# Signalling the end of the second attention per 128 tokens, and splitting four weight pieces by VectorE inside it

## What was changed

At the end of the second attention the first tile has a semaphore of its own (`pv_first`). Division, turn, copy, output product and the first statistics are signalled for each tile, and the tiles' output products lie in two banks of PSUM instead of one; for the last group the turned tiles do too. The two tiles of the second norm are signalled apart, and each is turned on its own. The high parts of pieces 9 to 12 are written by VectorE instead of ScalarE, and three of them are placed earlier in the order, among the items of the attention. The declarations of the semaphores `high_dve` and `pv_first` are left out here.

```diff
@@ -121,8 +121,9 @@
     other.k_rows other.k_high/0 other.k_low/0 other.k_high/1 late.attn/4 late.attn/5 other.k_norm other.k_low/1
     other.v_rows late.attn/6 set.split/9 other.k_turn/0 other.k_turn/1 late.attn/7 late.attn/8 late.attn/9
-    late.attn/10 late.attn/11 late.attn/12 late.attn/13 late.attn/14 late.attn/15 late.attn/16 late.attn/17
-    late.wo_first late.attn/18 set.split/10 set.split/11 late.wo late.no_norm set.split/12 late.z_norm late.z_turn
+    set.split/10 late.attn/10 late.attn/11 late.attn/12 set.split/11 late.attn/13 late.attn/14 set.split/12
+    late.attn/15 late.attn/16 late.attn/17
+    late.wo_first late.attn/18 late.wo late.no_norm late.z_norm late.z_turn
     late.route late.pick/0 late.gate_up/0 late.pick/1 late.gate_up/1 late.gate_up/2 late.gate_up/3 late.pick/2
...
@@ -144,6 +145,7 @@
 
 ORDER = steps(ORDER_TEXT)
+BY_VECTOR = 9
 SPLIT_ORDER = [step[1] for stream, step in ORDER if stream == SETUP and step[0] == "split"]
...
@@ -313,7 +315,8 @@
         SIM = [bank(0, SA), bank(0, SB_), bank(1, SA)]
         PV = [[bank(g, RS), bank(g, TR)] for g in range(GROUPS)]
-        OUT_TURN = bank(1, SB_)
+        OUT_TURN, LAST_TURN = bank(1, SB_), [bank(1, SB_), bank(1, SA)]
+        WO_PS = [bank(0, RS), bank(0, TR)]
         GATE_PS, UP_PS = [bank(0, SA), bank(0, SB_)], [bank(0, RS), bank(1, TR)]
...
@@ -322,6 +325,9 @@
         def one(src):
             return src[:, 0:SH]
+
+        def out_turn(g, t, q):
+            return LAST_TURN[t][:, q * P:(q + 1) * P] if g == GROUPS - 1 else both(OUT_TURN, q)[:, t * P:(t + 1) * P]
 
...
@@ -618,30 +625,32 @@
                            vc[:, g * HG:(g + 1) * HG, :].rearrange("p h d -> p (h d)"), start=True, stop=False)
                 for t in range(NT):
+                    if n == GROUP_END[g] and t > 0:
+                        last.then_inc(pv_first, 1)
                     for j in range(2):
                         last = mm(PV[g][t][:, h % HG * DV:(h % HG + 1) * DV], both(pr[:, n % SLOTS, :], j)[:, tile(t)],
                                   vt[:, 2 * kp + j, h, :], start=False, stop=(n == GROUP_END[g] and j == 1))
                 last.then_inc(pv_done, 1)
 
             def turn_group(g):
-                pe.wait_ge(arow_ready, g + 1)
                 if g > 0:
                     pe.wait_ge(aT_ready, g)
-                for q in range(PAIRS // GROUPS):
-                    for t in range(NT):
+                for t in range(NT):
+                    pe.wait_ge(arow_ready, g * NT + t + 1)
+                    for q in range(PAIRS // GROUPS):
                         at = (g * PAIRS // GROUPS + q) * P
-                        last = nc.tensor.transpose(both(OUT_TURN, q)[:, tile(t)], arow[:, t, at:at + P], ident)
-                last.then_inc(aT_psum, 1)
+                        last = nc.tensor.transpose(out_turn(g, t, q), arow[:, t, at:at + P], ident)
+                    last.then_inc(aT_psum, 1)
 
             def output_product(g):
 
-                pe.wait_ge(aT_ready, g + 1)
                 n = PAIRS // GROUPS
                 for t in range(NT):
+                    pe.wait_ge(aT_ready, 1 + (t + 1 if g == GROUPS - 1 else 0))
                     for q in range(g * n, (g + 1) * n):
-                        last = mm(bank(0, TR)[:, tile(t)], aT[:, q, tile(t)], W("Wo", q), start=(t + q == 0),
-                                  stop=(t == NT - 1 and q == PAIRS - 1))
-                return last
+                        last = mm(WO_PS[t][:, 0:P], aT[:, q, tile(t)], W("Wo", q), start=(q == 0), stop=(q == PAIRS - 1))
+                    if g == GROUPS - 1:
+                        last.then_inc(prod_psum[LATE], 1)
 
...
@@ -683,10 +692,12 @@
                 elif name == "wo":
                     turn_group(1)
-                    output_product(1).then_inc(prod_psum[LATE], 1)
+                    output_product(1)
                 elif name == "z_turn":
-                    pe.wait_ge(nrm_ready[LATE], 1)
-                    turn(bank(1, TR), nrm[:, LATE, :]).then_inc(nrmT_psum[LATE], 1)
+                    for t in range(NT):
+                        pe.wait_ge(nrm_ready[LATE], t + 1)
+                        last = nc.tensor.transpose(bank(1, TR)[:, tile(t)], nrm[:, LATE, tile(t)], ident)
+                    last.then_inc(nrmT_psum[LATE], 1)
                 elif name == "route":
...
@@ -763,7 +774,7 @@
                     act.wait_ge(kcf_ready, 1)
                     copy(kc16[:, :, 0:D1], kcf.rearrange("p (h d) -> p h d", d=D1)).then_inc(kc_high, 1)
-                elif name == "split":
+                elif name == "split" and piece < BY_VECTOR:
 
...
@@ -838,9 +849,15 @@
 
             def out_turned(g):
-                act.wait_ge(aT_psum, g + 1)
                 n = PAIRS // GROUPS
-                copy(aT[:, g * n:(g + 1) * n, :].rearrange("p q s -> p (q s)"), OUT_TURN).then_inc(aT_ready, 1)
+                if g < GROUPS - 1:
+                    act.wait_ge(aT_psum, (g + 1) * NT)
+                    copy(aT[:, g * n:(g + 1) * n, :].rearrange("p q s -> p (q s)"), OUT_TURN).then_inc(aT_ready, 1)
+                    return
+                for t in range(NT):
+                    act.wait_ge(aT_psum, g * NT + t + 1)
+                    copy(aT[:, g * n:(g + 1) * n, tile(t)], LAST_TURN[t][:, 0:n * P].rearrange("p (q s) -> p q s", s=P))\
+                        .then_inc(aT_ready, 1)
 
...
@@ -945,7 +962,10 @@
 
                     nm, _, _, _ = PIECES[piece]
-                    pool.wait_ge(high_done, 1 + SPLIT_ORDER.index(piece))
+                    if piece < BY_VECTOR:
+                        pool.wait_ge(high_done, 1 + SPLIT_ORDER.index(piece))
+                    else:
+                        pool.wait_ge(high_dve, 1 + piece - BY_VECTOR)
                     if nm in ("Wk", "Wv"):
...
@@ -1107,6 +1127,11 @@
                     dve.wait_ge(ctx1_psum, KEYS1_TURNED)
                     v.tensor_copy(kc[:, :, :].rearrange("p h k -> p (h k)"), bank(1, SA).bitcast(F16)).then_inc(kc_ready, 1)
+                elif name == "split" and piece >= BY_VECTOR:
+
+                    dve.wait_ge(slab_in[IN_G], 16)
+                    dve.wait_ge(low_done_g, piece - FIRST_G)
+                    v.tensor_scalar(piece16(piece, 0), W(PIECES[piece][0]), WS, None, ALU.mult).then_inc(high_dve, 1)
                 elif name == "shift":
...
@@ -1122,6 +1147,10 @@
                     last = v.bn_stats(stat[:, s, t, :], src[:, tile(t)])
                 then(last)
+                spread(s, twice)
+
+            def spread(s, twice=False):
+
                 for t in range(NT):
...
@@ -1276,25 +1305,35 @@
                 if name == "attn" and k - LAG in GROUP_END:
                     g = GROUP_END.index(k - LAG)
-                    dve.wait_ge(pv_done, GROUP_END[g])
                     heads_of = [PV[g][t][:, 0:HG * DV].rearrange("p (h d) -> p h d", d=DV) for t in range(NT)]
                     for t in range(NT):
-                        last = v.reciprocal(den[:, g, t, :], heads_of[t][:, :, D1])
+                        if t == 0:
+                            dve.wait_ge(pv_first, g + 1)
+                        else:
+                            dve.wait_ge(pv_done, GROUP_END[g])
+                        then(v.reciprocal(den[:, g, t, :], heads_of[t][:, :, D1]))
+                        v.tensor_tensor(heads(arow[:, t, g * HG * D1:(g + 1) * HG * D1]), heads_of[t][:, :, 0:D1],
+                                        den[:, g, t, :].unsqueeze(2).broadcast_to([P, HG, D1]), ALU.mult)\
+                            .then_inc(arow_ready, 1)
+                elif name == "wo":
+                    for t in range(NT):
+                        dve.wait_ge(prod_psum[LATE], t + 1)
+                        last = v.bn_stats(stat[:, LATE, t, :], WO_PS[t][:, 0:P])
                     then(last)
-                    for t in range(NT):
-                        last = v.tensor_tensor(heads(arow[:, t, g * HG * D1:(g + 1) * HG * D1]), heads_of[t][:, :, 0:D1],
-                                               den[:, g, t, :].unsqueeze(2).broadcast_to([P, HG, D1]), ALU.mult)
-                    last.then_inc(arow_ready, 1)
-                elif name == "wo":
-                    dve.wait_ge(prod_psum[LATE], 1)
-                    stats(LATE, bank(0, TR))
-                    centre_gain(LATE, bank(0, TR), row["lno_w"])
+                    spread(LATE)
+                    for t in range(NT):
+                        last = v.scalar_tensor_tensor(nrm[:, LATE, tile(t)], WO_PS[t][:, 0:P], mv[:, LATE, t, 0:1],
+                                                      row["lno_w"], ALU.subtract, ALU.mult)
+                    then(last)
                 elif name == "no_norm":
                     dve.wait_ge(lno_ready, 1)
                     add_normalised(LATE, 1, o_base[:, :])
                     stats(LATE, X[:, LATE, :])
                 elif name == "z_norm":
-                    normalise(LATE, 2, X[:, LATE, :])
```

(7 more changed lines are left out.)

## The computation

```python
def _L1_xattn_ref(x, latents, mask, ...):        # DIM 128, 8 heads of 64
    x, latents = layer_norm(x, ...), layer_norm(latents, ...)
    q = latents @ Wq
    k, v = jnp.split(jnp.concatenate([x, latents], axis=1) @ Wkv, 2, axis=-1)
    ...
    q, k = l2norm(q) * q_scale, l2norm(k) * k_scale
    attn = jax.nn.softmax(masked(q @ k.T * 8.0))
    out = (attn @ v).transpose(0, 2, 1, 3).reshape(b, m, 512)
    return layer_norm(out @ Wo, ln_o_w, ln_o_b)

def _L1_ffn_ref(x, ...):                         # 32 experts, top 6 of 4 groups, 64 wide, and a shared one
    ...
    return routed + shared_out

x = x + _L0_xattn_ref(_layernorm(x), ctx, ...)
x = x + _L0_ffn_ref(_layernorm(x), ...)
x = x + _L1_xattn_ref(ctx, _layernorm(x), mask, ...)
x = x + _L1_ffn_ref(_layernorm(x), ...)
```

## Baseline

| what | value |
|---|---|
| time, median of 3 (range) | 164.92 us (164.08 to 165.32) |
| the profiled execution: own time, span | 163.68 us, 161.9 us |
| spans of the eight cores | 157.2 to 161.9 us |
| TensorE busy, share of the span | 131.7 us, 81% |
| VectorE | 86.6 us, 54% |
| ScalarE | 73.4 us, 45% |
| GpSimd | 60.1 us, 37% |
| chain that ended last | TensorE 59%, VectorE 25%, ScalarE 5%, issue 5% |

### Its profile

How to read it: one execution, slowest core, us unless ns; L and a number is a source line. 1 busy time by engine, 2 the same in 40 slices (tenths; PEclk the granted TensorE clock), 3 DMA queues, 4 the chain that set the end, 5 groups by cost and what they waited for, 6 DMA issues and landing times.

```text
span 161.9 us, 2350 instructions; the slowest of 8 cores (157.2 to 161.9 us)
## 1 busy us (share of the span) xinstructions
PE 131.7 (81%) x813; PEld 96.2 (59%) x813; DVE 86.6 (54%) x286; ACT 73.4 (45%) x148; POOL 60.1 (37%) x84
## 2 busy tenths in 40 slices
PE   0389998796966999969599899999940687999993
PEld 0174533694753766735476778899930454677772
DVE  1486546745489498976967262002026493345552
ACT  3010341525244145538674899877760383222210
POOL 3225205539849234735465009600173352300000
PEclk9999999999978999999969999999999576999999
DMA  4996999000000000000000000000000000000000
GB/s 96 294 318 213 318 310 319 13 0 0 6 0 1 0 0 6 0 2 0 0 4 0 0 0 4 0 0 0 4 0 0 0 0 0 2 4 0 2 0 32
DMA packets 2092, 7.89 MB, mean 49 GB/s; under 512 B 544, under 2 KB 1104, under 8 KB 1696
## 3 DMA queue, kind: packets, MB, share of 16 engines
q1 hardware_dynamic: 1744, 7.64, 14.9%
q10 hardware_dynamic: 336, 0.10, 0.4%
HBM read 7.61 MB, written 0.13 MB: 48 GB/s over the span
## 4 chain that ended last, share of the span: by engine, by line
PE 59%; DVE 25%; ACT 5%; issue 5%; DMA 3%; POOL 2%; SPq 0%; DVEq 0%
PE PS L622 9%; PE PS L493 7%; PE PS L728 7%; DVE s_X L1228 4%; DVE s_nrm L1134 3%; PE PS L435 3%; DMA s_X<-x 3%; PE PS L437 3%; PE PS L436 3%; PE PS L516 3%; DVE s_stat L1123 3%; PE PS L424 3%; PE PS L722 2%; PE PS L676 2%; PE PS L677 2%
## 5 line engine op out<-in xcount | busy, mean ns | idle before, releaser
L958 POOL TENSOR_TENSOR s_rstd<-s_ve,s_mhalf 128x2 f32<-128x2 f32 x14 | 10.0, 711 | 24.2 <-DVE s_ve L1129 24.1
L863 ACT ACTIVATE s_pr<-PS,s_shift,s_rnk 128x256 f32<-128x256 f32 x32 | 16.2, 562 | 3.6 <-PE PS L677 3.4
L622 PEld LDWEIGHTS PS<-s_vt,s_pr 128*128 128x128 f32 x128 | 15.8, 192 | 1.1 <-issue 0.3
L622 PE MATMUL PS<-s_vt,s_pr 128*128 128x65 f32 x128 | 16.4, 271 | 0.1
L886 ACT ACTIVATE s_er<-PS 128x256 f32<-128x256 f32 x17 | 6.5, 384 | 14.8 <-PE PS L437 14.8
L424 PE MATMUL PS<-s_slab,s_nrm 128*128 128x128 f32 x22 | 6.0, 365 | 8.9 <-DVE s_nrm L1134 8.8
L728 PE MATMUL PS<-s_slab,s_pr 128*128 128x128 f32 x68 | 11.9, 301 | 0.0
L580 PE MATMUL PS<-s_slab,s_er 128*128 128x128 f32 x64 | 11.9, 311 | 0.0
L805 ACT ACTIVATE s_er<-PS,s_slab 128x256 f32<-128x256 f32 x16 | 7.4, 470 | 9.9 <-PE PS L437 9.9
L951 POOL TENSOR_SCALAR s_gbuf<-s_gbuf 128x512 f32<-128x512 f32 (+1 forms) x9 | 5.4, 600 | 16.4 <-ACT s_gbuf L744 15.9
L973 POOL TENSOR_TENSOR s_nnk<-s_ssk,s_mhalf 128x8 f32<-128x8 f32 x4 | 6.9, 1713 | 11.9 <-DVE s_ssk L1256 11.7
(11 more groups left out here) (228 smaller groups left out, 322.4 us busy)
## 6 DMA issues: line engine op xcount, KB each, us to landing
s_gbuf<-slab SPq DMA_DIRECT2D x1, 2176.0 KB, 19.4
s_slab<-slab SPq DMA_DIRECT2D x1, 1360.0 KB, 22.1
s_slab<-slab SPq DMA_DIRECT2D x1, 1024.0 KB, 12.0
s_slab<-slab SPq DMA_DIRECT2D x1, 768.0 KB, 8.0
s_RW<-rows SPq DMA_DIRECT2D x1, 532.0 KB, 6.2
s_slab<-slab SPq DMA_DIRECT2D x1, 516.0 KB, 9.5
s_slab<-slab SPq DMA_DIRECT2D x1, 404.0 KB, 4.5
s_X<-x SPq DMA_DIRECT2D x2, 128.0 KB, 3.8
```

The source lines that it names most:

```text
L622: last = mm(PV[g][t][:, h % HG * DV:(h % HG + 1) * DV], both(pr[:, n % SLOTS, :], j)[:, tile(t)], vt[:, 2 * kp + j, h, :], start=False, st ...
L863: last = nc.scalar.activation(both(pr[:, k % SLOTS, :], j), both(SIM[SIM_BANK[k]], j), ACT.Exp, bias=shift[:, :], scale=rnk[:, hf, t, hd:h ...
L958: g.tensor_tensor(rstd[:, s, :], ve[:, s, :], mhalf[:, 0:NT], ALU.pow).then_inc(rstd_ready[s], 1)
```

## On the chip

The edit saved 2.8% of the run time.

In the first comparison, four runs of each kernel, the changed kernel takes 160.31 us (159.94 to 160.72) and the kernel before 164.69 us: ratio 0.9722, 95% interval 0.9662 to 0.9783. Repeated on another chip with more runs, the change takes 160.54 us against 162.49: ratio 0.9855, interval 0.9794 to 0.9915. The two intervals do not meet; the difference between them lies in the kernel before. The ratios leave out runs in a slower state, for example one of 171.95 us with one die at a lower clock, and so are not the quotients of these medians; the profiled execution of the kernel before, 163.68 us, counts as such a run too.

What follows compares the result with a forecast made beforehand. The prediction took one serial chain, not an engine's throughput, to bound the kernel where the change acts. It summed 1.45 + 0.3 + 0.2 + 0.05 to 2.0 us saved, forecasting 162.9 us, range 162.0 to 164.2.

Steps and rivals of the forecast that it cites:

- the scaling: VectorE's scaling of the heads, 0.77 us before: starts under the last value products, one more dependent step, saves about 0.2 us.
- The gain per tile: From the last value product through VectorE's statistics: a pipeline of two tiles, where the second tile counts, saves 1.45 us.
- the turn: TensorE's turn of the heads after the scaling, 0.67 us before: two tiles save 0.25 us, somewhat less than half.
- the statistics: VectorE's statistics after the output product, 0.51 us before: two tiles save 0.25 us.
- The copy: ScalarE's copy of the turned heads, 0.61 us before: two tiles save 0.25 us.
- The output product: TensorE's output product after the copy, 1.17 us before: two tiles save 0.5 us.
- The second norm: Behind the statistics: its turn, 0.70 us for two tiles, starts a tile earlier and saves 0.3 us more.
- GpSimd's absence: GpSimd's last piece no longer runs beside the second norm: worth up to 0.1 us, counted as 0.05.
- The 0.2 us for ScalarE freed inside the attention: Moving the splits takes 0.62 us off ScalarE's full queue in the attention; 0.2 us counted as saved.
- A gap of 0.3 us on TensorE: Inside the attention, TensorE shows a gap of about 0.3 us where ScalarE's queue is full for a few microseconds.
- the starting level: Whole kernel: 2.0 us saved, subtracted from 164.92 us, the median of three runs, to forecast 162.9 us.
- The feared slower way: Expert products: bursts and gaps keep TensorE's clock low 7 us more, costing 3.5 us, 166.4 us; chance 0.05 slower by over 1%.

## Looking back

### Why the prediction was wrong on the time and close on the gain

**Main cause of the measured outcome.** The change shortens one serial stretch, from the last value product to the routing's logits, from 11.11 to 9.35 us (medians of eight cores): 1.76 us. The attention ahead of it is unchanged, 30.35 and 30.36 us. Compared on one chip with more runs (6 and 11), the whole change takes 160.54 us against 162.49, ratio 0.9855. Neither half gives the 1.76 alone: the tail with the splits left where they were saves 0.94 us of the stretch, the splits alone 0.17. The 0.65 that only the two together give is ScalarE's queue. With the splits at their old places a weight piece stands there ahead of the copy of the turned rows, waits for GpSimd's work on the piece before and then takes 0.63 us, so that the copy starts 1.52 us after the last value product and not 0.83. With ScalarE writing the pieces at the new places the stretch was 9.35 us as well, so their place counts and not the engine. The first comparison's difference, 164.69 to 160.31, is 4.4 us; what it has above this gain was not seen again, and is dealt with below.

**The gain per tile, forecast at 1.45 us, came out close by luck; its terms were wrong.** The prediction took about half of each of four steps and 0.2 us of the scaling. From the end of the last value product (117.57 us on the profiled core before, 115.66 after) to the end of the statistics (121.75 and 118.47) the chain measured 4.18 us before and 2.81 after, 1.37 less. The scaling saved 0.3 where 0.2 was forecast, the turn 0.23 and the statistics 0.20 where 0.25 each was. The copy left the chain altogether, 0.61 where 0.25 was forecast, since TensorE turns the second tile while ScalarE copies the first. The output product saved nothing, 1.17 us before and 1.20 after, where 0.5 was forecast: TensorE starts it on the first tile as soon as the copy is there and then runs both tiles without a gap, so its two halves stand end to end. The longest step stays whole, and of the steps ahead of it only the first tile's part still counts; halving each is the wrong picture, and the two large errors, the copy and the product, happened to cancel.

**The second norm, forecast at 0.3 us for the turn and 0.05 for GpSimd's absence, gave 0.39:** from the scaling's start to the turn's end 1.53 us before and 1.14 after. About 0.2 is the turn, and 0.17 is VectorE no longer slowed by GpSimd's last piece: with the four pieces moved and nothing else changed, the scaling took 0.60 us instead of 0.78. That last price was set too low, and the turn's gain too high.

**The 0.2 us for ScalarE freed inside the attention was wrong.** The attention took 30.35 us before, 30.36 after. A gap of 0.3 us on TensorE that the prediction read as ScalarE's doing did not close when the work was moved. The reverse does cost: with ScalarE writing all four pieces inside the attention it took 30.56.

**The step that failed is the starting level.** The prediction subtracted its gain of 2.0 us from 164.92, the median of three runs, and so put the time at 162.9 and no lower than 162.0; it allowed nothing for how far the slowest core's level moves by itself. The same kernel measured 163.28 and 162.49 us on two other chips, with runs from 161.8 to 165.0 (one of 171.95 apart); the changed kernel measured 160.31 and 160.54. From 162.49 the same subtraction gives 160.5, which is what was measured there. In the first comparison itself the level held, with a fourth run, at 164.69, and the difference was 4.4; that its larger part is the level of those runs and not a gain of the change is inferred from the repetition on another chip, and is not shown on the first. The metric is the slowest of eight cores, and the cores of one execution of before lay 4.7 us apart. In the profiled pair the slowest core moved by 3.7 us, and 1.99 of that was one core of the kernel before whose TensorE stayed at the lower clock level until 36 us, when the other seven had left it by 26 us; the change doesn't touch that stretch. The gain of 2.0 was close to the 1.95 of the larger comparison, in part by luck, since 0.2 of it was counted where nothing was gained.

**The feared slower way did not come.** TensorE's granted clock was expected, at worst, to stay at the lower of its two levels (1.2 and 2.4 GHz) for 7 us more of expert products. From the routing's weights to the end of the last computation, cores take either 23.7 or 25.2 us, the longer when the granted clock falls once more at about the time the expert products begin. Of the cores traced in the three kernels whose stretch to the logits was above 10 us, 7 of 24 show the longer time; of the three with 9.35 us, 1 of 24. That would be a small extra gain, about 0.4 us on a core's mean by these counts (1.48 times the difference of the shares), but the counts are small and no run was made to test it.

**What stays open.** Why all four runs of the kernel before in the first comparison lay at 164.08 us or above. None of the four has a trace; the traced execution is another, of 163.68 us, and only there is the slow start of one core shown. The comparison was not repeated on that chip, so it is not excluded that the change gains more there. Open too is the way from the logits to the routing's weights: its median fell from 5.89 us to 5.60 with the change, but it was 6.08 with ScalarE writing the pieces at the new places, so it is not counted here as the change's. On core 1 of the kernel before, a small VectorE instruction there ran beside a GpSimd product and took 0.63 us; on core 2, where it came ahead of that product, it took 0.22.

### What to carry to other kernels

Split a serial tail into tiles when several engines take turns on it, and before doing so look for other work in their queues just there: a weight piece ahead of one copy, with its wait, took 0.65 us from a gain of 1.76. Estimate such a pipeline by its longest step whole, plus the first tile of what comes before and the last tile of what comes behind. And where the metric is the slowest of several cores, read the gain from each core's stages, and take the level from more than three runs.

### What the runs showed of the hardware that was not expected

The profile's clock column reads 1.00 ahead of a core's first clock record, whatever TensorE's pace is. Core 6 of the kernel before, in the stretch in which its products took 1.6 to 1.7 times those of core 1 (busy times of the engines, then clock, DMA share, GB/s):

```profile
28.00:36.00 8.00, 6.98 (x29) 5.87 (x29) 4.43 (x12) 3.39 (x8) 3.69 (x6) 1.00 0.05 19
```

Its first record is the rise at 36.01 us. The turn of two tiles took 0.63 us ahead of the first record on core 1, 0.38 behind it, and 0.69 on core 6 at 126.42 us, where the records give 0.50; so the pace ahead of the first record is near that of the lower level.

The Trainium skill, on the page "TensorE: Matmul & The Clock Gate" (section "What's actually happening"), says that the slow clock is the default and that activity releases it, which fits a first record that is a rise on all 48 traced cores. Its section "Seeing it yourself" warns that the recorded clock events are not always to be trusted; here the events agree with the lengths of equal instructions, and only the stretch ahead of the first event is missing.

VectorE can be slowed by GpSimd working on SBUF at the same time, but is not by every GpSimd instruction. In the kernel after, core 2, the first weight piece ran wholly beside GpSimd's power of 128x8 elements and took 0.42 us; the second met GpSimd's residual sum of 128x256 and took twice as long; the third met nothing:

```profile
95.28 1.64 POOL L993 TENSOR_TENSOR s_nnk<-s_ssk,s_mhalf 128x8 f32<-128x8 f32 x1 [8.16 <-DVE s_ssk L1285]
...
96.31 0.42 DVE L1134 TENSOR_SCALAR s_gbuf<-s_gbuf 128x512 f16<-128x512 f32 x1
...
101.24 0.73 POOL L1007 TENSOR_TENSOR s_o_base<-s_X,s_RW 128x256 f32<-128x256 f32 x1
...
101.39 0.86 DVE L1134 TENSOR_SCALAR s_gbuf<-s_gbuf 128x512 f16<-128x512 f32 x1 [4.66 <-POOL s_gbuf L972]
...
104.30 0.43 DVE L1134 TENSOR_SCALAR s_gbuf<-s_gbuf 128x512 f16<-128x512 f32 x1 [2.05 <-POOL s_gbuf L972]
```

The Trainium skill's page "GPSIMD Engine Reference" (section "Specifications") says that GpSimd's interfaces to SBUF are shared with VectorE and that some forms of VectorE instruction contend for them. The trace agrees that the two engines get in each other's way, with 0.86 against 0.43 us here and 0.78 against 0.60 in the second norm; whether these instructions are of the forms that the page means, no run shows.
